# Bias rows and conditioning weights loaded in two pieces, value and query weights requested earlier, lookup on two lower and four upper banks

## What was changed

- The lookup keeps two banks for lower halves and four for upper halves instead of three pairs. DVE applies the top bit once for two chunks (1024 elements a partition) instead of once a chunk, so twice a tile instead of four times; a lower bank is free again after ScalarE's copy alone.
- The first query weights (`wq`) are requested ahead of the stores of `y_d` instead of behind them.
- In the first stage of the second net `late` (conditioning weights, value bias, value weights) stands ahead of the store of mask 4 and the load of edge counts 8 instead of behind them.
- `bv`, `bo` and `m_b2` are loaded as 112 and 13 partitions (`wide`) instead of 125 at once, the conditioning weights as 16 rows and 1 row instead of 17 at once. The wait of SyncE for the conditioning weights stands at the end of its part of the stage instead of inside `late`.

```diff
@@ -1102,11 +1102,11 @@
                                      A["L1_gnn_cond1"][0:1].rearrange("a c d -> (a c) d")).then_inc(rows_in, 16)
                     for g in range(RG, 2 * NGRP):
                         load(g)
+                    sp.dma_start(place.raw_b[:].rearrange("p k n -> p (k n)"),
+                                 A["L1_gnn_wq"][0:1].rearrange("a c d -> (a c) d")).then_inc(rows_in, 16)
                     for t in range(NS_T):
                         sp.wait_ge(yc_act, t + 1)
                         sp.dma_start(y_d[t * 128:(t + 1) * 128, :], ysb[:, t, :]).then_inc(y_stored, 16)
-                    sp.dma_start(place.raw_b[:].rearrange("p k n -> p (k n)"),
-                                 A["L1_gnn_wq"][0:1].rearrange("a c d -> (a c) d")).then_inc(rows_in, 16)
                     for t in range(NT):
                         sp.wait_ge(added, t + 1)
                         wide(sp, x_d[t * P:(t + 1) * P, :], T.X[:, t, :], T.spilled)
@@ -1179,12 +1179,13 @@
 
                     def chunk(q):
                         t, a, c = q // 4, q // 2 % 2, q % 2
-                        if q >= 3:
-                            pe.wait_ge(low, q - 2)
-                            pe.wait_ge(high, q - 2)
                         for u in range(2):
                             g = 4 * c + 8 * u
-                            ins = mm(T.ps[:, 2 * (q % 3) + u, :], R.hot[:, t * 128:(t + 1) * 128],
+                            if u == 0 and q >= 2:
+                                pe.wait_ge(low, q - 1)
+                            if u == 1 and q >= 4:
+                                pe.wait_ge(high, (q - 4) // 2 + 1)
+                            ins = mm(T.ps[:, (q % 2, 2 + q % 4)[u], :], R.hot[:, t * 128:(t + 1) * 128],
                                      tab[:, a, g:g + 4, :].rearrange("e g h -> e (g h)"), start=True, stop=True)
                         ins.then_inc(picked, 1)
 
@@ -1262,7 +1263,7 @@
                         act.wait_ge(picked, q + 1)
                         if t >= 2:
                             act.wait_ge(hs_ready, t - 1)
-                        s.copy(sel[:, t % 2, a, 4 * c:4 * c + 4, :], T.ps[:, 2 * (q % 3), :].rearrange("p (g h) -> p g h", g=4)
+                        s.copy(sel[:, t % 2, a, 4 * c:4 * c + 4, :], T.ps[:, q % 2, :].rearrange("p (g h) -> p g h", g=4)
                                ).then_inc(low, 1)
 
                     def keep_s(t):
@@ -1344,12 +1345,11 @@
 
                     def look(t):
                         u = t % 2
-                        for q in range(4 * t, 4 * t + 4):
-                            a, c = q // 2 % 2, q % 2
-                            dve.wait_ge(low, q + 1)
-                            v.copy_predicated(sel[:, u, a, 4 * c:4 * c + 4, :], mask(0, t).broadcast_to([128, 4, HID]),
-                                              T.ps[:, 2 * (q % 3) + 1, :].rearrange("p (g h) -> p g h", g=4)).then_inc(high, 1)
-                        dve.wait_ge(high, 4 * t + 4)
+                        for a in range(2):
+                            dve.wait_ge(low, 4 * t + 2 * a + 2)
+                            v.copy_predicated(sel[:, u, a, 0:8, :], mask(0, t).broadcast_to([128, 8, HID]),
+                                              T.ps[:, 2 + 2 * a:4 + 2 * a, :].rearrange("p b (g h) -> p (b g) h", g=4)).then_inc(high, 1)
+                        dve.wait_ge(high, 2 * t + 2)
                         for k in range(1, 4):
                             w = 8 >> k
                             do(v.copy_predicated(sel[:, u, :, 0:w, :], mask(k, t).unsqueeze(1).broadcast_to([128, 2, w, HID]),
@@ -1635,11 +1635,11 @@
                     store_mask(3)
                     sp.wait_ge(mask_out[2], 32)
                     load_pairs(7)
+                late(sp, cw_ready, cw_next, made, a_in, unit_made, v_in)
+                if masks:
                     store_mask(4)
                     sp.wait_ge(mask_out[3], 32)
                     load_pairs(8)
-                late(sp, cw_ready, cw_next, made, a_in, unit_made, v_in)
-                if masks:
                     store_mask(5)
                     sp.wait_ge(mask_out[4], 32)
                     load_pairs(9)
@@ -1649,6 +1649,8 @@
                         sp.wait_ge(mask_out[t], 32)
                 if source == "mlp":
                     sp.wait_ge(stored, 32 * NT)
+                if three or not last:
+                    sp.wait_ge(cw_next, 96)
 
             @block.gpsimd
             def _(pool):
@@ -1665,7 +1667,7 @@
                         nc.gpsimd.tensor_tensor(g(t), g(t), M.x[:, t % 3, :], ALU.add).then_inc(summed, 1)
                         pool.wait_ge(summed, 2 * t + 1)
                     if t == 0:
-                        pool.wait_ge(bias_in, 16)
+                        pool.wait_ge(bias_in, 32)
                     nc.gpsimd.tensor_tensor(g(t), g(t), bvo[:, 2, :], ALU.add).then_inc(summed, 1)
 
                 def split(k):
@@ -1903,7 +1905,7 @@
                         split(M.raw_a, M.a[0], k_high)
                     if n == len(order) - 3:
                         if three:
-                            act.wait_ge(v_in, 32)
+                            act.wait_ge(v_in, 48)
                             split(M.raw_b, M.b[0], v_high)
                         else:
                             act.wait_ge(a_in, 16)
@@ -2256,7 +2258,9 @@
 
         def load_cond(sp, L, k, cw_in):
             for r in range(0, CR, 32):
-                sp.dma_start(T.cw[r:r + CH + 1, :, :].rearrange("p j d -> p (j d)"), one(par(f"cond{k}", L))).then_inc(cw_in, 16)
+                rows, src = T.cw[r:r + CH + 1, :, :].rearrange("p j d -> p (j d)"), one(par(f"cond{k}", L))
+                sp.dma_start(rows[0:CH, :], src[0:CH, :]).then_inc(cw_in, 16)
+                sp.dma_start(rows[CH:CH + 1, :], src[CH:CH + 1, :]).then_inc(cw_in, 16)
 
         def qkv_loads(L, first):
             def loads(sp, b_in, w_in, bias_in, a_in):
@@ -2274,16 +2278,15 @@
                 sp.wait_ge(cw_ready, 2)
                 load_cond(sp, L, 2, cw_next)
                 sp.wait_ge(unit_made, 12)
-                sp.dma_start(bvo[:, 0, :], bro("bv", L)).then_inc(v_in, 16)
+                wide(sp, bvo[:, 0, :], bro("bv", L), v_in)
                 sp.dma_start(flat(M.raw_b), one(par("wv", L))).then_inc(v_in, 16)
-                sp.wait_ge(cw_next, 48)
             return loads, late
 
         def mlp_loads(L, last):
             def loads(sp, b_in, w_in, bias_in, a_in):
                 sp.dma_start(flat(M.raw_b), one(par("m_w1", L))).then_inc(w_in, 16)
                 sp.dma_start(bqk[:, 3, :], one(par("m_b1", L))).then_inc(b_in, 16)
-                sp.dma_start(bvo[:, 2, :], bro("m_b2", L)).then_inc(bias_in, 16)
+                wide(sp, bvo[:, 2, :], bro("m_b2", L), bias_in)
 
             def late(sp, cw_ready, cw_next, made, a_in, unit_made, v_in):
                 sp.wait_ge(made, NT)
@@ -2291,14 +2294,13 @@
                 if not last:
                     sp.wait_ge(cw_ready, 2)
                     load_cond(sp, L + 1, 1, cw_next)
-                    sp.wait_ge(cw_next, 48)
             return loads, late
 
         def attend(L, last):
             def rest(sp, rest_in):
                 sp.dma_start(flat(M.raw_a), one(par("wo", L))).then_inc(rest_in, 16)
-                sp.dma_start(bvo[:, 1, :], bro("bo", L)).then_inc(rest_in, 16)
-            attention(nc, T, M, mask_d, rest, 32)
+                wide(sp, bvo[:, 1, :], bro("bo", L), rest_in)
+            attention(nc, T, M, mask_d, rest, 48)
             rows_stage(nc, T, M, "attn", "mlp", g_d, x_d, *mlp_loads(L, last), bvo[:, 1, :], bqk, bvo, last=last)
 
         rows_stage(nc, T, M, "first", "qkv", g_d, x_d, *qkv_loads(0, True), None, bqk, bvo, pairs=pairs, mask_d=mask_d)
```

## The computation

```python
# expert layer, one expert tidx per row; GRID = 16
hn = jax.nn.sigmoid(jnp.einsum('nd,nhd->nh', xf, Wd[tidx]))
idx = jnp.clip((hn * GRID).astype(jnp.int32), 0, GRID - 1)
base = jnp.take_along_axis(spline_bases[tidx], idx[..., None], axis=-1)[..., 0]
slope = jnp.take_along_axis(spline_slopes[tidx], idx[..., None], axis=-1)[..., 0]
hs = base + slope * (hn * GRID - idx)
y = jnp.einsum('nh,ndh->nd', hs, Wu[tidx]) * scale[tidx][:, None]
...
# second graph net, block i of 4
y = _cond_layer_norm(x, cond, s1_w[i], s1_b[i], b1_w[i], b1_b[i])
q = (y @ wq[i] + bq[i]).reshape(N, H, Dh) * Dh ** (-0.5)
k = (y @ wk[i] + bk[i]).reshape(N, H, Dh)
v = (y @ wv[i] + bv[i]).reshape(N, H, Dh)
...                                   # softmax over the edges of each row
x = x + out.reshape(N, D) @ wo[i] + bo[i]
y = _cond_layer_norm(x, cond, s2_w[i], s2_b[i], b2_w[i], b2_b[i])
x = x + jax.nn.relu(y @ m_w1[i] + m_b1[i]) @ m_w2[i] + m_b2[i]
```

## Baseline

| what | value |
|---|---|
| time, median of 3 runs | 2838.58 us (2836.15 to 2843.61) |
| time of the profiled execution | 2841.96 us |
| its span | 2840.2 us |
| busy share: PE, PE weight load | 87%, 75% |
| busy share: DVE, ACT, POOL | 63%, 51%, 42% |
| lookup, 743 to 819 us: PE, DVE, ACT busy | 36.80, 66.13, 24.81 us; granted clock 0.63 |
| rows back and first stage of the second net, 892 to 1032 us: PE, DVE, ACT, POOL busy | 83.98, 71.24, 76.11, 70.76 us; DMA share 0.74 |
| an attention and the stage behind it, 1056 to 1256 us: PE busy | 190.07 us; DMA share 0.14 |

### Its profile

How to read it: one execution, slowest core, us unless ns; L and a number is a source line. 1 busy time by engine, 2 the same in 40 slices (tenths; PEclk the granted TensorE clock), 3 DMA queues, 4 the chain that set the end, 5 groups by cost and what they waited for, 6 DMA issues and landing times. The chain is left out here.

```text
span 2840.2 us, 38784 instructions
## 1 busy us (share of the span) xinstructions
PE 2469.0 (87%) x13385; PEld 2134.1 (75%) x13385; DVE 1795.0 (63%) x3379; ACT 1445.0 (51%) x3096; POOL 1182.5 (42%) x870
## 2 busy tenths in 40 slices
PE   3799999637675789999989989989999999998999
PEld 3588777536565667877878878978878878777997
DVE  2788888463642636766556776457776367677862
ACT  1677777422245646655445654346654266545431
POOL 2588888763775533234012252022260032363420
PEclk9999999858778799999999999999999999999999
DMA  8445545139446752021221011111022120221101
GB/s 255 110 93 117 109 92 119 5 105 280 111 119 167 220 147 64 19 56 44 62 55 36 19 55 62 44 54 47 7 73 69 40 69 19 64 65 34 57 14 34
DMA packets 177902, 228.02 MB, mean 80 GB/s; under 512 B 113775, under 2 KB 126250, under 8 KB 170289
## 3 DMA queue, kind: packets, MB, share of 16 engines
q1 hardware_dynamic: 90958, 197.04, 23.7%
q0 software_dynamic: 86752, 28.51, 6.0%
HBM read 177.10 MB, written 40.15 MB: 76 GB/s over the span
## 5 line engine op out<-in xcount | busy, mean ns | idle before, releaser
L2241 POOL TENSOR_SCALAR prob<-prob,rden,linked 125x1250 f32<-125x1250 f32 x160 | 223.7, 1398 | 841.5 <-DVE rden L2208 841.5
L626 POOL DMA_INDIRECT pairs<-late_cnt,late_idx x160 | 345.7, 2161 | 126.5 <-DMA pairs<-late_cnt,late_idx 77.7
L2159 ACT CAST prob_high<-ps 125x375 fp32r<-125x375 f32 (+1 forms) x480 | 231.1, 503 | 267.4 <-PE ps L2121 261.3
L2200 DVE CUSTOM_DVE_ANT_0 prob<-ps,mask 125x1250 f32<-125x1250 f32 x160 | 233.1, 1457 | 129.1 <-PE ps L2097 106.2
L2213 DVE TENSOR_TENSOR prob_low<-ps,prob_high 125x375 fp32r<-125x375 f32 (+1 forms) x480 | 269.7, 585 | 46.6 <-ACT prob_high L2159 46.6
L356 POOL DMA_INDIRECT Hg<-h_rows,dsti x160 | 221.3, 1383 | 132.8 <-issue 96.9
L2110 PE MATMUL ps<-ident,prob 125*125 125x125 f32 x1600 | 252.3, 273 | 17.2 <-POOL prob L2241 10.6
L585 PE MATMUL ps<-onehot,mhi 125*128 125x512 f32 (+1 forms) x960 | 246.0, 364 | 21.3 <-DVE onehot L460 12.9
L2110 PEld LDWEIGHTS ps<-ident,prob 125*125 125x125 f32 x1600 | 232.3, 187 | 29.7 <-POOL prob L2241 22.9
L585 PE MATMUL ps<-onehot,mlo 125*128 125x512 f32 (+1 forms) x960 | 239.3, 358 | 0.0
L2151 ACT ACTIVATE prob<-prob,top 125x1250 f32<-125x1250 f32 x160 | 214.7, 1342 | 45.2 <-DVE top L2200 36.5
(11 more groups left out here) (453 smaller groups left out, 5932.5 us busy)
## 6 DMA issues: line engine op xcount, KB each, us to landing
mask<-mask_d SPq DMA_DIRECT2D x40, 546.9 KB
sg_wd<-L_ffn_Wd SPq DMA_DIRECT2D x32, 512.0 KB
w_ring<-L_ffn_Wd SPq DMA_DIRECT2D x16, 1024.0 KB, 15.0
w_ring<-L_ffn_Wu SPq DMA_DIRECT2D x16, 1024.0 KB, 5.4
pairs<-zeros POOLq DMA_DIRECT2D x18, 625.0 KB, 26.3
keyrow<-keys_d SPq DMA_DIRECT2D x40, 244.1 KB
kept<-g_d SPq DMA_DIRECT2D x40, 224.0 KB
g_d<-kept SPq DMA_DIRECT2D x30, 224.0 KB
```

The lines of the kernel that those rows point to most:

```text
L626: nc.gpsimd.indirect_dma_start(pairs[a][:, :], bass.IndirectOffsetOnAxis(T.E.late_idx[:, c:c + 1], 0), T.E.late_cnt[:, c:c + 1], None, com ...
L2159: s.copy(M.pt[0][:, n % 3, 0:w], T.ps[0:P, 3 + n % 4, 0:w]).then_inc(high, 1)
L2200: v.tensor_tensor_reduce(M.prob[:, r, :], S(u)[0:P, 0:N], M.mask[:, it % MASKS, :], 1.0, 3.0e38, ALU.add, ALU.min, M.top[:, r:r + 1]).then ...
L2241: nc.gpsimd.tensor_scalar(M.prob[:, r, :], M.prob[:, r, :], M.rden[:, r:r + 1], T.linked[:, it:it + 1], ALU.mult, ALU.mult).then_inc(norme ...
```

## On the chip

About level: a run takes 0.22% less time than it did.

The changed kernel took 2834.98 us (median of 12 runs, 2829.64 to 2836.61) against 2840.64 us for the kernel before on the same chips: a ratio of 0.9978, 95% interval 0.9970 to 0.9986, so 6 us or 0.22% faster. The forecast was 14.5 us.

What follows compares the result with a forecast made beforehand. Most of the span was taken as bound by TensorE's own work in attention and projections, the lookup as paced by DVE. Gains of 6.5 + 1 + 6 + 1 = 14.5 us gave 2824 us, from 2815 to 2834.

Steps and rivals of the forecast that it cites:

- Lookup: Lookup and the gather behind it: DVE's nine waits for lower-half copies go, wide passes cost the same, 6.5 us gained.
- Value weights and edge counts in the first stage: Second net's first stage: value weights requested earlier are there in time, last edge counts come sooner; net 6 us gained.
- The counterweight: First stage of the second net: edge counts 8 queue behind the value weights and may hold key units some 2 us.
- The prediction's way to the other side: First stage: value weights and biases starve the mask chain, ScalarE holds key units some 15 us; time ends at 2842 us.
- Low clock after the pause: First stage of the second net: a little gain from TensorE not restarting at a low clock, within the net 6 us.
- Bias rows: Spread biases elsewhere matter little, since their readers come late: an estimated 1 us over three blocks.
- Query weights out of the gather's way: Gather behind the lookup: query weights moved out of its way give an estimated 1 us.

## Review

### Why the prediction was wrong

The change made the kernel 6 us faster (2834.98 us, ratio 0.9978), not 14.5 us, because asking for the conditioning weights, value bias and value weights ahead of mask 4 and edge counts 8 cost about 14 us (with some 5 us of uncertainty). With that order alone put back the kernel took 2818.67 us, ratio 0.9930 (0.9913 to 0.9948). The other parts were together worth about 20 us, more than was forecast.

- **Lookup: 6.5 us forecast, right and a little small.** DVE's waits for the lower halves went from nine (6.6 us) to one (1.5 us). The forecast gave the wider passes no gain, from the 1427 ns that a pass over 1024 elements out of SBUF takes. Out of PSUM it takes 1321 ns against 1438 ns for two narrow ones, and over 20 passes that is 2.3 us. The lookup alone gave a ratio of 0.9972, some 8 us (0.9960 to 0.9984), and the first stage behind it kept its length (151.81 against 151.85 us).
- **Value weights and edge counts in the first stage: 6 us of gain forecast; this step failed.** It reasoned that weights which come sooner let the value tiles start sooner, and that edge counts 9 which come sooner are a gain too. Both came sooner: ScalarE's wait for the weights went from 8.0 us to nothing, GpSimd's for the counts from 14.65 to 0.61 us. The stage grew instead, from 151.85 to 160.16 us, and with the order put back it is 142.72 us, so the order costs 17.4 us there. The larger share is a wait that no semaphore shows. DVE makes the low half of the value weights with four instructions that read two SBUF tensors. They used to run while GpSimd waited for edge counts 9. Now GpSimd runs one count and three masks over them, and the four take 12.36 us instead of 2.50. With GpSimd's last three masks held until the split was done they took 4.40 us, the stage fell by 11.2 us and the kernel by about 6 us, to a ratio of 0.9957 (0.9942 to 0.9971). The forecast's 6 us were there, but from the two-piece transfers and not from the order: the stage is 9.1 us shorter than before with them in the old order.
- **The counterweight, "some 2 us" for key units held by edge counts 8: too small.** GpSimd waits 4.52 us for them and ScalarE, whose copies of the keys stand behind its work on the masks, 6.55 us for GpSimd. TensorE's waits for DVE's low keys come to 8.0 us, against 3.7 us with the order put back. With GpSimd's masks held behind the split these waits are still 7.4 us, and the stage is 6.2 us longer than with the order put back. The prediction's way to the other side had this chain right and its size too large: ScalarE was to hold the key units some 15 us.
- **Low clock after the pause: named as a small gain, it stayed a loss.** TensorE idles 8.21 us ahead of the first value tile, and the granted clock is then 0.50 (1.2 GHz) up to 1027.5 us and 1.00 (2.4 GHz) from 1030 us. Its first four products take 2.07 us, where 1.09 us is their time at full clock. Before, it idled 6.26 us and restarted at 2.07 us as well. With the order put back it doesn't pause, the granted clock is 1.00, and the first four take 1.09 us.
- **Bias rows: an estimated 1 us; mis-sized.** With all bias rows and conditioning weights in two pieces and nothing else changed the ratio was 0.9944, with those of the first stage alone 0.9987: about 12 us between them, with intervals of 3 us to either side on each. The prediction put them low because their readers come late, and so looked at the reader of the bias alone. The transfers of rows that are issued behind it are read at once: behind the four attentions GpSimd waited 5.5 us for them before, in three waits, and 0.6 to 1.9 us in the four kernels with pieces. In the last block the stretch from the request of the first MLP weights to that of the second took 57.68 to 58.83 us in the four kernels with whole rows and 55.76 to 56.21 us in the four with pieces. From the first mask load of the first attention to the first weights of the last layer the traces show 1484.9 to 1491.0 us with whole rows and 1475.4 to 1485.4 us with pieces, 5.7 us apart on average. The rest of the 12 us is not located. The trace of the kernel with pieces alone is of the slowest of its six executions (2830.79 us, median 2823.48), so part of it may lie there.
- **Query weights out of the gather's way: an estimated 1 us; not seen.** From the first store of `y_d` to the first row store took 15.6 to 16.2 us in the five kernels that request them behind the stores, and 17.5, 19.8 and 20.4 us in the three that request them ahead. In the last two GpSimd's own scatter-adds of edge counts, and no longer the stores, were what the gather waited for at the end. The forecast took it that the gather always waits for the stores. This part was not tried alone, so whether the early request slows the scatter-adds, and costs rather than gives, is open.

The Trainium skill, "SBUF — State Buffer", section "Who interferes with whom", says that a DVE instruction with two SBUF inputs contends with a GpSimd instruction that reads SBUF, and that the port pair the two share is an exclusive lock. By that rule each of the four would wait out one GpSimd instruction. The trace agrees: they took 2.6 to 3.4 us each, the length of the count and masks beside them (2.87 to 3.34 us), and 0.68 us with GpSimd at rest.

### What to carry to other kernels

Before moving a request forward, ask what the work that it feeds will run beside, and what the work behind it in the queue will run beside. A step with two SBUF inputs on DVE may be cheap only because GpSimd happens to be waiting; the profile then shows no wait, only a longer instruction, so compare the ns of one at each place. Count a small, badly shaped transfer by what is queued behind it, not by who reads it: here three of 68 KB held up the 1 MB of value weights, for which ScalarE waited 8.0 us instead of 0.4 us. Parts of a change should be timed apart, since here one part took back about 14 us of what the others gave.

### What the runs showed of the hardware that was not expected

- DVE's 128x512 subtraction with two SBUF inputs takes 0.69 us beside an idle GpSimd and up to 3.36 us beside GpSimd's 125x1250 subtraction, which itself goes from 2.9 to 3.3 us.
- A transfer of 17 rows of 4 KB is slow for its size. SyncE waited 11.0 us for three of them (68 KB each), and 3.0 us when they were loaded as 16 rows and 1 row. The Trainium skill, "DMA: Bandwidth & Descriptors", section "Why a DMA increments its semaphore by 16 and not by 1", says that a transfer runs on the largest number of DMA engines, up to 16, that divides its slowest dimension on both sides. By that rule 17 rows use one engine, 125 rows five, and 16 or 112 rows all sixteen; no run here shows the engines themselves, but the waits for the 17-row transfers agree with it.
- A predicated copy of 1024 elements out of two PSUM banks takes 1321 ns, against 719 ns for each half.
- With the lookup faster, GpSimd's scatter-adds of edge counts have less room ahead of the gather. Before, it waited 11.0 us for the stores of `y_d`, with the new lookup alone 8.1 us, in the changed kernel 5.3 us. In two other kernels, the changed one with masks held and the changed one with the order put back, its own last transfer ended the wait, which was 2.6 us.
